# New per-engine orders of the same stages in a two-block transformer kernel

**Profiler page.** The page is one execution under the profiler, slowest core; times in us unless marked ns, Lnnn a source line. Parts: engine busy times, 40 slices in busy tenths (PEclk is TensorE's granted clock), DMA queues, the critical chain, the costliest instruction groups (busy, mean ns, idle before and its releaser), DMA issues. The chain is left out here.

```text
span 524.7 us, 8496 instructions; the slowest of 8 cores (495.9 to 524.7 us)
## 1 busy us (share of the span) xinstructions
PE 449.8 (86%) x2978; PEld 324.4 (62%) x2978; DVE 270.4 (52%) x678; ACT 263.8 (50%) x627; POOL 188.3 (36%) x252
## 2 busy tenths in 40 slices
PE   3529899999999999987653778999999789999995
PEld 2315555765665667765432546778798567777894
DVE  3415232233432342456634899874337989744254
ACT  3102223223333345488833638788754548867662
POOL 0211322133221225234320486644215656723230
PEclk9999999999755565779955698999999979999999
DMA  4144232025000006100000530001101200011001
GB/s 121 27 53 57 38 58 22 1 69 60 3 0 3 0 2 202 30 0 2 0 0 0 180 90 1 1 1 34 31 1 60 72 20 33 2 32 31 1 2 40
DMA packets 15102, 18.10 MB, mean 34 GB/s; under 512 B 3226, under 2 KB 10708, under 8 KB 15060
## 3 DMA queue, kind: packets, MB, share of 16 engines
q1 hardware_dynamic: 15060, 17.56, 15.3%
HBM read 7.46 MB, written 0.52 MB: 15 GB/s over the span
## 5 line engine op out<-in xcount | busy, mean ns | idle before, releaser
L654 DVE TENSOR_REDUCE a_negm<-bank 128x2 fp32r<-128x512 f32 (+1 forms) x48 | 33.1, 691 | 70.4 <-PE bank L408 42.8
L2250 ACT ACTIVATE l_probs<-bank,l_negm,l_rn 128x128 f32<-128x128 f32 x128 | 56.8, 461 | 9.2 <-DVE l_negm L2042 9.0
L736 POOL TENSOR_SCALAR_AFFINE_SELECT a_probs<-a_probs 128x256 f32<-128x256 f32 (+1 forms) x48 | 23.1, 484 | 101.3 <-ACT a_probs L812 101.3
L2167 POOL TENSOR_TENSOR l_probs<-l_probs,l_rec 128x512 f32<-128x512 f32 x32 | 33.6, 1059 | 46.6 <-DVE l_rec L2050 46.6
L812 ACT ACTIVATE a_probs<-bank 128x512 f32<-128x512 f32 x48 | 27.9, 596 | 43.8 <-PE bank L447 43.5
L2151 POOL TENSOR_TENSOR l_qk<-l_ra,l_rb 128x512 f32<-128x512 f32 x32 | 40.7, 1277 | 13.1 <-DVE l_rb L2008 12.6
L447 PE MATMUL bank<-a_qk_stack 25*128 25x256 f32 (+1 forms) x128 | 36.5, 424 | 2.7 <-DMA a_qk_stack<-a_negT 2.6
L1799 PE MATMUL bank<-l_qkT 64*64 64x128 f32 x256 | 37.5, 288 | 0.0
L447 PEld LDWEIGHTS bank<-a_qk_stack 25*128 25x128 f32 x128 | 29.0, 306 | 9.2 <-issue 5.8
L1724 PE MATMUL bank<-l_wsplit,l_hsplit 128*128 128x512 f32 x96 | 32.0, 452 | 1.9 <-DVE l_rb L2008 1.0
L1834 PE MATMUL bank<-l_pT,l_ve 128*64 128x64 f32 x256 | 32.6, 228 | 1.1 <-ACT l_oT L2273 1.1
(11 more groups left out here) (271 smaller groups left out, 1114.1 us busy)
## 6 DMA issues: line engine op xcount, KB each, us to landing
a_qk_stack<-a_qk_halves SPq DMA_DIRECT2D x8, 256.0 KB
l_hv<-l_hsplit SPq DMA_DIRECT2D x8, 256.0 KB, 2.4
l_ve<-l_v SPq DMA_DIRECT2D x8, 256.0 KB, 3.2
l_wqkv<-in_wqkv SPq DMA_DIRECT2D x2, 768.0 KB, 4.4
a_qk_stack<-a_qk_halves SPq DMA_DIRECT2D x8, 128.0 KB
l_hs<-l_h SPq DMA_DIRECT2D x8, 128.0 KB, 2.1
l_ve<-l_v SPq DMA_DIRECT2D x8, 128.0 KB, 3.1
l_w<-in_w SPq DMA_DIRECT2D x2, 341.0 KB, 4.7
```

Source lines behind the costliest of these rows:

```text
L654: nc.vector.tensor_reduce(negm[:, p, h:h + n, 0 if k == 0 else 1], sbank[at % 2][:, :].rearrange("p (h k) -> p h k", h=n), axis=AX_X, op=A ...
L736: last = nc.gpsimd.affine_select(heads[:, :, 0, :], heads[:, :, 0, :], [[0, n], [1, P]], ALU.is_ge, 0.0, base=0, channel_multiplier=-1)
L2167: nc.gpsimd.tensor_tensor(probs[:, c, :, :], probs[:, c, :, :], rec[:, p, c, :].unsqueeze(2).to_broadcast([P, PAIRS, P]), ALU.mult).then_i ...
L2250: last = nc.scalar.activation(probs[:, c, k, :], sbank[c % 2][:, k * P:(k + 1) * P], ACT.Exp, bias=negm[:, p, c, k:k + 1], scale=rn[:, p, ...
```

**Timings so far.**

- time, median of 2 runs: 526.33 us (526.27 to 526.39)
- profiled execution, its own time: 526.42 us
- span of its slowest core (core 5): 524.7 us
- spans of the 8 cores: 495.9 to 524.7 us
- mean granted TensorE clock, core 5: 0.878
- PE busy: 449.8 us, 86% of the span
- DVE busy: 270.4 us, 52%
- ACT busy: 263.8 us, 50%
- POOL busy: 188.3 us, 36%

**Reference program.**

```python
# block 0
h = layernorm(x) * (1 + ca) + sa
x = x + ga * attn0(h)      # 16 heads of 8, rope, causal with a window of 128, softmax
h = layernorm(x) * (1 + cb) + sb
x = x + gb * experts(h)    # top-1 of 8 experts, layer norm, gelu MLP of 32
# block 1
h = layernorm(x) * (1 + ca) + sa
x = x + ga * recurrent(h)  # rms norms, sigmoid gates, a scan over the tokens, gated MLP
h = layernorm(x) * (1 + cb) + sb
x = x + gb * local(h)
def local(x):              # DEPTH = 2 layers
    h = shift_token(x); q, k, v = split(h @ wqkv)        # 8 heads of 64
    q, k = rotary_xpos(l2norm(q) * qs, l2norm(k) * ks)
    x = x + local_attention(q, k, v) @ wo                # blocks of 64, this one and the one before
    h = layernorm(shift_token(x)) * lg + lb
    a, g = split(h @ w1 + b1); return x + (a * gelu(g)) @ w2 + b2
```

**Modification.** Only numbers in the tables change: every stage, its instructions, its waits and its buffers stay. All tables but those with a single row of unchanged places are new. The diff, cut to the tables of SyncE and the main rows of the others:

```diff
# first stretch, SyncE: load(0) is the condition, load(1) its first weights, load(2) x of unit 0,
# load(3) ident, load(8) the mask, load(9) and load(10) x of units 2 and 3,
# load(11), load(12) the other modulation weights, load_late ten loads of the experts and the recurrent half
-            (load(0), 0, (0,)),
+            (load(0), 0, (3,)),
             (load(1), 0, (1,)),
-            (load(2), 0, (2,)),
-            (load(3), 0, (3,)),
-            (load(4), 0, (4,)),
+            (load(2), 0, (0,)),
+            (load(3), 0, (2,)),
+            (load(4), 0, (6,)),
             (load(5), 0, (5,)),
-            (load(6), 0, (6,)),
+            (load(6), 0, (4,)),
             (load(7), 0, (7,)),
-            (load(8), 0, (8,)),
-            (ones_rows, 0, (9,)),
-            (stack, 0, (10, 13, 19, 26,)),
-            (load(9), 0, (11,)),
+            (load(8), 0, (14,)),
+            (ones_rows, 0, (11,)),
+            (stack, 0, (15, 16, 22, 26,)),
+            (load(9), 0, (9,)),
             (load(10), 0, (12,)),
-            (load(11), 0, (16,)),
+            (load(11), 0, (8,)),
-            (load(12), 0, (18,)),
+            (load(12), 0, (13,)),
-            (load_late, 0, (25,)),
+            (load_late, 0, (10,)),
...
# first stretch, TensorE
-            (xT, 0, (1, 6, 14, 66,)),
-            (proj_q, 0, (2, 7, 18, 70,)),
-            (out_bias, 0, (3,)),
-            (proj_k, 0, (4, 8, 22, 74,)),
-            (proj_v, 0, (5, 11, 49, 79,)),
-            (scores(0), 0, (9, 34, 76, 120,)),
-            (scores(1), 0, (10, 36, 78, 127,)),
+            (xT, 0, (1, 5, 9, 22,)),
+            (proj_q, 0, (2, 6, 10, 46,)),
+            (out_bias, 0, (12,)),
+            (proj_k, 0, (3, 7, 11, 60,)),
+            (proj_v, 0, (4, 8, 19, 71,)),
+            (scores(0), 0, (13, 31, 79, 114,)),
+            (scores(1), 0, (14, 34, 82, 117,)),
...
-            (neg_t(0), 0, (16, 48, 97, 140,)),
+            (neg_t(0), 0, (24, 48, 101, 144,)),
...
-            (scores_t(0), 0, (23, 59, 109, 150,)),
+            (scores_t(0), 0, (32, 56, 115, 156,)),
...
-            (modulations, 0, (72,)),
-            (out_t, 0, (82, 111, 161, 200,)),
-            (proj_o, 0, (86, 116, 164, 202,)),
-            (y_t, 0, (89, 123, 168, 205,)),
+            (modulations, 0, (17,)),
+            (out_t, 0, (72, 111, 163, 200,)),
+            (proj_o, 0, (76, 125, 168, 203,)),
+            (y_t, 0, (77, 134, 174, 206,)),
...
# first stretch, TensorE, the experts and the recurrent half
-            (y_t, 0, (144, 179, 208, 228,)),
-            (gates_xT, 0, (172, 197, 213, 231,)),
+            (y_t, 0, (145, 181, 210, 223,)),
+            (gates_xT, 0, (162, 193, 214, 227,)),
...
-            (out_t, 0, (237, 246, 249, 255,)),
+            (out_t, 0, (245, 250, 254, 255,)),
...
# second stretch, SyncE
-                (shift, 0, (0, 2, 4, 7, 14, 16, 19, 22,)),
-                (load_qkv, 1, (1,)),
-                (shift_again, 0, (3, 6, 9, 11, 15, 17, 21, 23,)),
+                (shift, 0, (0, 1, 2, 7, 14, 15, 19, 20,)),
+                (load_qkv, 1, (8,)),
+                (shift_again, 0, (3, 4, 9, 10, 16, 17, 21, 22,)),
...
# second stretch, TensorE
-                (bias, 0, (0, 115,)),
-                (xT, 0, (1, 2, 3, 6,)),
-                (proj(0), 0, (4, 13, 20, 33, 120, 131, 143, 156,)),
-                (proj(1), 0, (5, 15, 24, 39, 121, 133, 144, 161,)),
-                (proj_v(0), 0, (7, 12, 16, 71, 124, 132, 146, 182,)),
-                (proj(2), 0, (8, 17, 27, 43, 125, 137, 147, 168,)),
+                (bias, 0, (3, 123,)),
+                (xT, 0, (0, 1, 2, 13,)),
+                (proj(0), 0, (4, 10, 17, 36, 120, 128, 140, 156,)),
+                (proj(1), 0, (5, 11, 23, 43, 121, 132, 141, 163,)),
+                (proj_v(0), 0, (7, 18, 44, 72, 126, 137, 162, 194,)),
+                (proj(2), 0, (6, 12, 25, 50, 125, 133, 147, 167,)),
...
# second stretch, ScalarE (Sqrt in root, Exp in exps, Gelu in gelu)
-                (high_qkv, 0, (0, 68,)),
-                (modulate, 0, (1, 2, 4, 7,)),
+                (high_qkv, 0, (1, 79,)),
+                (modulate, 0, (0, 2, 3, 17,)),
...
-                (root, 0, (15, 20, 37, 44, 109, 113, 139, 140,)),
-                (exps(0), 0, (22, 31, 48, 57, 116, 123, 145, 153,)),
-                (exps(1), 0, (23, 35, 50, 60, 117, 127, 146, 155,)),
-                (exps(2), 0, (25, 45, 53, 65, 119, 129, 150, 159,)),
+                (root, 0, (11, 18, 31, 47, 106, 111, 124, 143,)),
+                (exps(0), 0, (20, 29, 45, 60, 113, 126, 140, 154,)),
+                (exps(1), 0, (22, 34, 48, 65, 114, 129, 142, 160,)),
+                (exps(2), 0, (24, 38, 54, 71, 118, 134, 146, 161,)),
...
-                (exps(3), 0, (29, 46, 55, 70, 122, 133, 152, 161,)),
+                (exps(3), 0, (25, 41, 59, 74, 121, 135, 153, 165,)),
...
-                (gelu(0), 0, (79, 86, 92, 98, 174, 179, 186, 191,)),
+                (gelu(0), 0, (82, 86, 92, 99, 173, 179, 187, 191,)),
```

More of the change, by code:

```diff
@@ L527, in tensor @@
[L527 to L546, removed]
@@ L547, in tensor @@
[L547 to L550 removed]
+            (xT, 0, (1, 5, 9, 22,)),
[5 more added lines that the diff above has]
+            (scores(1), 0, (14, 34, 82, 117,)),
+            (scores(2), 0, (15, 36, 85, 120,)),
@@ new lines, in tensor @@
+            (scores(3), 0, (16, 38, 86, 128,)),
+            (scores(4), 0, (18, 49, 87, 131,)),
+            (neg_t(0), 0, (24, 48, 101, 144,)),
+            (scores(5), 0, (20, 54, 91, 135,)),
+            (neg_t(1), 0, (25, 67, 107, 154,)),
+            (scores(6), 0, (21, 57, 92, 138,)),
+            (scores(7), 0, (23, 64, 96, 146,)),
+            (scores_t(0), 0, (32, 56, 115, 156,)),
+            (scores(8), 0, (26, 65, 102, 150,)),
+            (scores_t(1), 0, (33, 62, 116, 158,)),
+            (scores(9), 0, (27, 66, 103, 152,)),
@@ new lines, in tensor @@
+            (scores_t(2), 0, (35, 63, 118, 159,)),
+            (scores_t(3), 0, (37, 80, 119, 170,)),
+            (neg_t(2), 0, (30, 73, 110, 165,)),
+            (scores(10), 0, (28, 68, 104, 155,)),
+            (scores_t(4), 0, (39, 81, 121, 171,)),
+            (scores(11), 0, (29, 74, 113, 157,)),
+            (scores_t(5), 0, (40, 83, 122, 177,)),
+            (values(0), 0, (41, 70, 124, 173,)),
+            (scores_t(6), 0, (42, 84, 132, 179,)),
+            (back(0), 0, (43, 75, 127, 178,)),
@@ new lines, in tensor @@
+            (values(1), 0, (44, 88, 130, 186,)),
+            (neg_t(3), 0, (45, 78, 129, 180,)),
+            (scores_t(7), 0, (50, 89, 136, 183,)),
+            (back(1), 0, (47, 98, 133, 189,)),
+            (scores_t(8), 0, (51, 90, 139, 184,)),
+            (values(2), 0, (58, 100, 143, 192,)),
+            (scores_t(9), 0, (52, 93, 141, 187,)),
+            (scores_t(10), 0, (53, 94, 142, 188,)),
+            (back(2), 0, (61, 105, 148, 195,)),
+            (scores_t(11), 0, (55, 99, 147, 191,)),
@@ L706, in vector @@
[L706 to L710, removed]
+            (first_modulations, 0, (4,)),
+            (measure, 0, (2, 5, 8, 11,)),
+            (normalise, 0, (3, 9, 12, 13,)),
+            (out_bias, 0, (21,)),
+            (rotate(0), 0, (6, 10, 16, 41,)),
+            (rotate(1), 0, (7, 15, 20, 42,)),
+            (masks, 0, (14,)),
@@ new lines, in vector @@
+            (maxima(0), 0, (17, 31, 52, 73,)),
+            (maxima(1), 0, (18, 32, 53, 74,)),
+            (maxima(2), 0, (19, 33, 54, 78,)),
+            (maxima(3), 0, (22, 34, 55, 79,)),
+            (maxima(4), 0, (23, 39, 58, 80,)),
+            (maxima(5), 0, (24, 40, 59, 85,)),
+            (maxima(6), 0, (25, 44, 62, 86,)),
+            (maxima(7), 0, (26, 45, 64, 90,)),
+            (maxima(8), 0, (27, 46, 65, 91,)),
+            (maxima(9), 0, (28, 47, 66, 95,)),
+            (maxima(10), 0, (29, 48, 67, 96,)),
@@ L711, in vector @@
+            (maxima(11), 0, (30, 51, 72, 98,)),
+            (divide(0), 0, (37, 50, 77, 109,)),
+            (divide(1), 0, (38, 63, 81, 114,)),
+            (divide(2), 0, (43, 68, 92, 117,)),
+            (divide(3), 0, (49, 69, 99, 118,)),
+            (modulations, 0, (35,)),
+            (gated_bias, 0, (36,)),
+            (add, 0, (56, 83, 106, 124,)),
+            (stats, 0, (57, 84, 108, 125,)),
         )
@@ L753, in gpsimd @@
         return (
[L754 to L769, removed]
+            (inverse_root, 0, (0, 3, 4, 5,)),
+            (add_terms, 0, (1, 6, 8, 24,)),
+            (low_half, 0, (2, 7, 15, 26,)),
+            (blocked(0), 0, (9, 22, 37, 54,)),
+            (blocked(1), 0, (10, 23, 38, 58,)),
+            (blocked(2), 0, (11, 25, 40, 59,)),
+            (blocked(3), 0, (12, 27, 41, 61,)),
+            (blocked(4), 0, (13, 28, 43, 62,)),
+            (blocked(5), 0, (14, 29, 44, 63,)),
+            (blocked(6), 0, (16, 31, 45, 64,)),
+            (blocked(7), 0, (17, 32, 46, 65,)),
+            (blocked(8), 0, (18, 33, 47, 67,)),
```

(69 more changed lines are left out.)

341 lines of the change are left out of this document (124 added, 217 removed).

**Estimate beforehand.** The prediction took TensorE's work plus its gaps to bound the kernel, with only idle time able to move. From 526.3 us it took 3, 3 and 4 us and added 2.5, giving 518.8, stated as 519 us, range 507 to 531.

**Effect.** The kernel now needs 7.4% less time.

| | before | after |
|---|---|---|
| time, median | 529.38 us (525.73 to 538.36, 10 runs) | 490.93 us (488.5 to 504.21, 11 runs) |
| span of the slowest core, profiled | 524.7 us (core 5) | 488.7 us (core 4) |
| spans of the 8 cores | 495.9 to 524.7 us | 478.3 to 488.7 us |
| PE busy | 449.8 us | 418.9 us |
| ACT busy | 263.8 us | 252.8 us |

The ratio is 0.9264, with a 95% interval of 0.9214 to 0.9313: the new tables make the kernel faster by 7.4%. The first pair of runs of the kernel before had 526.33 us; the 529.38 us belong to the comparison with the new one.

The account below looks back on a forecast made before the run.

Parts of the forecast that it names:

- Only idle time can move; the time is TensorE's plus its gaps: Whole kernel: nothing is added or removed, so TensorE's work stays and only its gaps can shrink.
- In the long middle of the first stretch a new order can win nothing: First stretch, middle: PE busy 40.00 of 40 us at clock 0.50, without a gap, so no gain.
- A third of the 9.5 us hole in the front is filled, 3 us: First 56 us: unit 2's transposes and q, k projections move ahead of unit 0's stacked queries and keys wait; 3 us gained.
- 3 us at the barrier: the bias matmuls come behind the transposes: Barrier: MLP bias matmuls, 2.41 us opening the chain, move behind the first transposes; unit 0's projections wait less; 3 us gained.
- 18 us of gaps in the second stretch, of which 4 us close: Rest of second stretch: PE busy 205.98 of 224 us, leaving 18 us of gaps; 4 us allowed as gain.
- Four more function changes in the second stretch cost 2.5 us: Second stretch: Sqrt, Exp, Gelu changes go from 10 to 14, 1.28 us each; half of 5.1 us counted as loss.
- The strongest way to the other side: softmax starts 8 us later and all behind it, 537 us: Late loads and mask delay softmax 8 us, function changes add 5 us, barrier's 3 us kept; slower by over 2%: 0.09.

**Why the prediction was wrong.**

**The measured outcome and its main cause.** The new tables took the kernel from 529.4 to 490.9 us. Undoing one part at a time shows three gains. The second stretch's tables are worth 17.3 us (with them alone undone: 508.2 us), the order of the attention 14.7 us (505.7 us), and the place of the last unit's root and gate in ScalarE's order, in the tail of the first stretch, 8.6 us (499.6 us). That is 40.6 us of undone parts for a gain of 38.5 us. Measured by the ratios to the kernel before, which ran beside each, the parts are 3.7, 3.0 and 2.0% for a gain of 7.4%; so they are not quite apart. The main cause is that the same 2978 matmuls keep TensorE busy for less time: 416.6 us instead of 436.1 by the median of the cores, 418.9 instead of 449.8 on the slowest. In the second stretch this is shown to come in part from TensorE's order, as stages that write different halves of the partitions now stand next to each other (8.8 us when only they are taken apart). In the attention it is in part such overlap, and in part that TensorE is busy for less time at half rate (a median of 132 us instead of 146, with the time before a core's first recorded change of clock counted as half rate, as its matmuls show); which of the two leads there was argued from traces, and no run takes them apart. The rest is that the recurrence of the last unit starts ahead of output stages that nothing waits for, and that the clock doesn't fall in that wait.

**"Only idle time can move; the time is TensorE's plus its gaps."** This is the step that failed, and the forecast of 519 us with it. It took PE's busy time as fixed. In the second stretch the busy time of the same 1960 matmuls went from 217.67 us (core 5 before) to 206.53 us (core 4 after), and the idle time from 22.3 to 19.5 us: four fifths of what that stretch gained was inside the busy time. By the median of the cores the busy time fell from 216.5 to 206.4 us and the idle time from 23.0 to 20.1. A row whose matmuls last 222 ns each while they start every 58 ns has most of its cost in how they overlap, and the order decides what stands beside what. The plainest piece is the pair of value stages of 16 matmuls each that write different halves of the partitions. In the new order the two follow each other in 16 of 16 cases, before in 1. With nothing but these pairs taken apart the kernel took 499.7 us, 8.8 us more, and a pair that takes 1.83 us as one piece takes 1.08 + 1.12 us as two.

**"In the long middle of the first stretch a new order can win nothing."** Wrong, for the same reason and at a price of 14.7 us. The forecast read 40.00 of 40 us busy at 0.50 as a full row. Busy all through at 0.50 says that the stretch ran at half rate; it doesn't say that it must. After the change the same window reads 0.72 and holds 241 matmuls instead of 173, which is the ratio of the clocks (346 and 335 matmuls when each is divided by its clock). Two things are behind the gain in the traces. The first is full-rate time: from the start to the last gate of the attention TensorE had 38.7 us of it by the median, 34.7 before, and 29.2 when the old order of the attention alone was put back. The second is overlap: 27 pairs of score stages of different units are neighbours in TensorE's order, where it was 18, and all score matmuls of core 0 together, half-rate time counted as half, fell from 51.3 to 48.2 us (51.2 with the old order of the attention). What is saved so in a stretch at half rate counts twice. The attention ended 9.5 us sooner by the median of the cores, and 15 us sooner at its latest.

**"A third of the 9.5 us hole in the front is filled, 3 us."** The front did gain, but not by this mechanism: that the sign came right is luck. The waits of TensorE in the first 60 us add up to 27.0 us after and 27.5 us before, so nothing was filled. What the new front does is take the projections of the later units ahead of the first softmax and out of the attention, where one of them makes PE wait 3.2 us. With the front alone undone the kernel took 500.3 us, 9.4 us more, and TensorE had 32.0 us of full rate in the attention instead of 38.7. The clock can be up to 6.7 us of it, an estimate from this difference; what makes half rate last longer is open.

**"3 us at the barrier: the bias matmuls come behind the transposes."** They do, and it gained nothing. From the first normalisation (`l_xhat`) to the first rotation of the queries and keys it took 9.3 us on every core before and takes 10.3 us after; to the third rotation it is 13.7 and 13.9 us by the median. The forecast took the 2.41 us of bias matmuls at the head of the chain as lost. But they started at 284.24 us, 1.2 us ahead of the first normalisation at 285.42, so they ran for the most part while there was nothing to transpose: the first transposes came 1.1 us behind the first normalisation before and 0.7 us after. In their new place they stand in front of the first projections, with 2.07 us on the chain.

**"18 us of gaps in the second stretch, of which 4 us close."** Near for the gaps, and far off for the stretch. By the median its idle time fell by 2.9 us (23.0 to 20.1), but the stretch as a whole became 13.3 us shorter, and its tables are worth 17.3 us of the kernel's time. The other 10.1 us came out of the busy time, for which the sum had no term.

**"Four more function changes in the second stretch cost 2.5 us."** The count was right, 14 where it was 10, and the price was not to be seen: the stretch became 13.3 us shorter with four loads more. Half of the premise was also read from one stretch alone. In the first stretch the loads fell from 24 to 16, so the kernel has 30 instead of 34, and ScalarE is busy 252.8 us instead of 263.8; four loads of 1.28 us are 5.1 of these 11.0 us. How the order does this is plain in the tail of the first stretch. Timeline of ScalarE, core 0 before:

```profile
256.14 1.28 ACT L1470 ACT_TABLE_LOAD   x1
257.44 0.42 ACT L1470 ACTIVATE f_om<-f_om 128x256 f32<-128x256 f32 x1
258.48 1.28 ACT L1475 ACT_TABLE_LOAD   x1
268.32 0.47 ACT L1475 ACTIVATE f_sig<-bank,f_half 128x256 f32<-128x256 f32 x1 [8.56 <-PE bank L1123]
268.81 1.28 ACT L1480 ACT_TABLE_LOAD   x1
```

and after:

```profile
240.39 1.28 ACT L1470 ACT_TABLE_LOAD   x1
241.82 0.42 ACT L1470 ACTIVATE f_om<-f_om 128x256 f32<-128x256 f32 x1
242.25 1.28 ACT L1448 ACT_TABLE_LOAD   x1
243.87 0.46 ACT L1475 ACTIVATE f_sig<-bank,f_half 128x256 f32<-128x256 f32 x1
244.36 0.51 ACT L1480 ACTIVATE f_sig<-f_sig,f_one_half 128x256 f32<-128x256 f32 x1
```

L1470 is the square root, L1475 a tanh, L1480 and L1448 are gelu. Before, the tanh behind the root loads a table and the gelu behind it another. After, a gelu comes first, and the tanh and gelu behind it run without a load, 0.49 us apart. Every load in these rows takes 1.28 us. The Trainium skill, "ScalarE activation tables: per-element evaluation and per-set limits", section "What a function is on this engine", puts functions of two sets one load of 1283 ns apart and functions of one set none; by that, the trace agrees, with 1283 ns in every group of loads. Which function came first in a run thus decides whether a tanh and a gelu cost two loads or none.

**The tail that the forecast left out.** It had no term for the stretch between the attention and the barrier. There the last unit's root was at 257.44 us on core 0 before, and the output stage that follows its recurrence waited 8.56 us on ScalarE until 268.32. After, the root is at 241.82; counted from the end of the attention on that core it comes 5.3 us sooner. With that unit's root and gate put back behind the output stages of another unit, the kernel took 499.6 us, 8.6 us more. From the end of the attention to the barrier it then took 66.1 instead of 60.6 us by the median, and 67.6 instead of 57.2 on the slowest core. On one core the root moved 3.8 us and the barrier 8.4; a stretch of 16 us ahead of it ran at 0.50 instead of 0.90. Over all cores the tail had 20.9 us of full rate instead of 29.4, so the wait lost the clock too.

**The strongest way to the other side: softmax starts 8 us later and all behind it, 537 us.** (Its terms, 8 and 5 us less the 3 us at the barrier, add up to 536.) Its condition came true and more: the first exponential is at 71 us, where it was at 50. The conclusion failed: the attention still ended 9.5 us sooner. The start of softmax was not on the path that set the end: PE is busy nearly without a gap from there on, and what set the end was how soon it got through its matmuls.

**Held against a rival.** One could hold that all is a matter of when TensorE gets its full rate. The second stretch speaks against it: its clock is 0.95 before and after, and it gained 13.3 us. The rival isn't settled for the first stretch. There the counts of full-rate time leave room for up to 9.5 of the 15.6 us that the old order of the attention adds, and for most of what the last unit's place in ScalarE's order is worth. An attempt to bring the full rate forward, with ten extra matmuls in the wait of the front of the kernel before, left the time as it was (530.2 us, ratio 1.0021, from 0.9971 to 1.0072). It filled only 3 us of the wait and left 6.78 us idle; full rate came for that moment, was lost again, and came back at about 100 us as without them. So it neither bears the rival out nor excludes it.

**What to carry to other kernels.**

A busy TensorE is not a fixed amount: read its clock beside each row before comparing counts of matmuls. Where matmuls last four times as long as their starts are apart, compare the start-to-start time of the same lines, and put stages that write or read different parts of the array next to each other. On an engine with tables of functions count the loads in every stretch, not in one, and look at which function leads each run. In a tail, put what feeds the last unit's serial chain ahead of output stages that nobody waits for, and look for the clock that such a wait loses besides. And when a chain shows an instruction late, check whether it is the first of its kind there: the mark has to be the same one in both kernels.

**What the runs showed of the hardware.**

- Two stages of 64-column matmuls that write different halves of the partitions save 0.37 us when they are neighbours, with 4 to 5 ns between starts at the seam, and 154 ns behind the last matmul of a stage when the next one is of another kind.
- Starts of matmuls of different stages can interleave. This is the timeline of the kernel before, core 0:

```profile
105.38 0.32 PE L400 MATMUL bank<-a_qk_stack 24*128 24x128 f32 x1
105.39 0.38 PE L447 MATMUL bank<-a_qk_stack 25*128 25x256 f32 x1
105.54 0.27 PE L400 MATMUL bank<-a_qk_stack 24*128 24x128 f32 x1
105.62 0.28 PE L447 MATMUL bank<-a_qk_stack 25*128 25x256 f32 x1
```

L400 belongs to the score stage of one unit and L447 to that of another, one place behind it in TensorE's order; yet the first two of L447 start between those of L400. The Trainium skill, "TensorE: Matmul & The Clock Gate", section "The mechanism" of Part 3, says "MATMULs are pc-monotone in start AND end"; these starts differ from it, and the measurement decides.

- The granted clock can read 1.00 where the rate was half. In the window 36 to 99 us of core 0 it reads 1.00 in the kernel before and 0.50 in the kernel with the ten extra matmuls, with the same counts and the same busy time:

```profile
36.00:99.00 63.00, 59.40 (x240) 35.31 (x244) 22.67 (x50) 16.67 (x32) 15.82 (x30) 1.00 0.28 38
```

The durations settle it (core 1 before, 0 to 80 us, and then 100 to 120 us; busy, mean ns of one):

```profile
L365 PE MATMUL bank<-a_hT,a_w 128*128 128x256 f32 x12 | 6.2, 673 | 1.3 <-ACT a_hT L787 1.3
```

```profile
L365 PE MATMUL bank<-a_hT,a_w 128*128 128x256 f32 x4 | 1.2, 419 | 0.0
```

So the row of 1.00 was at 1.2 GHz, and the granted clock reads 1.00 as long as a core has had no change yet. On core 5 before, the first change is at 134 us, so its mean clock of 0.878 counts 134 us at half rate as full, and means of this kind are not to be compared between kernels.

- Ten matmuls ahead of a wait brought the full rate from 28.5 to 35.0 us (granted clock 1.00), of which PE was idle for 4.9 us; from 36 us on it read 0.50.
- On core 0 of the kernel before, PE was busy 59.40 of 63 us at that half rate before 2.4 GHz came back. What brings it back could not be found with these runs.
